# Head outputs packed without denominators, normalised from PSUM, and two small copies moved to the head of an expert tile

**Profile.** The page is one execution under the profiler, slowest core; times in us unless marked ns, Lnnn a source line. Parts: engine busy times, 40 slices in busy tenths (PEclk is TensorE's granted clock), DMA queues, the critical chain, the costliest instruction groups (busy, mean ns, idle before and its releaser), DMA issues. The chain is left out here.

```text
span 2237.8 us, 42888 instructions
## 1 busy us (share of the span) xinstructions
PE 1724.0 (77%) x13667; PEld 1461.6 (65%) x13668; DVE 1075.3 (48%) x3011; ACT 814.4 (36%) x1533; POOL 725.9 (32%) x626
## 2 busy tenths in 40 slices
PE   3788888888767377773678878888847399999997
PEld 2677777777556355553466656666535289999997
DVE  3554454543256423334545545455236645555553
ACT  2243443433356311111244444344323144444443
POOL 4121121110057555554111111111038654444442
PEclk9798998988879789996789889899865599999998
DMA  4323323322032246653433233232062223334422
GB/s 113 101 78 83 100 76 83 95 63 73 7 120 97 92 100 111 107 101 76 122 88 94 76 93 85 73 91 78 10 212 76 76 64 76 79 80 107 90 40 40
DMA packets 166673, 191.73 MB, mean 86 GB/s; under 512 B 15442, under 2 KB 146868, under 8 KB 166324
## 3 DMA queue, kind: packets, MB, share of 16 engines
q1 hardware_dynamic: 135092, 149.69, 23.4%
q0 software_dynamic: 28416, 40.03, 9.9%
q10 hardware_dynamic: 3072, 0.79, 0.2%
HBM read 113.73 MB, written 75.67 MB: 85 GB/s over the span
## 5 line engine op out<-in xcount | busy, mean ns | idle before, releaser
L653 ACT ACTIVATE a_probs<-a_scores_t 128x384 f32<-128x384 f32 (+1 forms) x512 | 270.1, 545 | 433.3 <-PE a_scores_t L814 225.4
L557 DVE TENSOR_REDUCE a_row_max<-a_scores 128x2 f32<-128x512 f32 x256 | 170.9, 686 | 170.6 <-PE a_scores L799 168.9
L419 POOL TENSOR_TENSOR a_rest<-a_qk,a_parts 128x1024 f32<-128x1024 f32 x32 | 67.9, 2123 | 433.6 <-ACT a_parts L590 433.6
L1767 ACT ACTIVATE e_h<-e_h,t_up_bias 128x256 f32<-128x256 f32 x272 | 110.5, 444 | 231.6 <-PE e_h L1803 229.4
L1685 POOL DMA_INDIRECT out_rows<-e_y,e_token x68 | 111.0, 1632 | 249.6 <-DVE e_y L1741 229.6
L554 DVE TENSOR_REDUCE a_row_max<-a_scores 128x1 f32<-128x128 f32 x256 | 73.0, 285 | 197.5 <-PE a_scores L796 196.3
L1818 PE MATMUL e_y_bank<-e_down_hi,e_hidden_hi 128*128 128x256 f32 x544 | 160.3, 295 | 3.5 <-DVE e_hidden_lo L1714 2.2
L1803 PE MATMUL e_h<-e_xs_hi,e_up_hi 128*128 128x256 f32 x544 | 155.8, 286 | 1.7 <-DVE e_xs_lo L1706 1.7
L1818 PE MATMUL e_y_bank<-e_down_hi,e_hidden_lo 128*128 128x256 f32 x544 | 156.1, 287 | 1.1 <-issue 1.1
L1818 PE MATMUL e_y_bank<-e_down_lo,e_hidden_hi 128*128 128x256 f32 x544 | 156.0, 287 | 1.1 <-issue 1.1
L1803 PE MATMUL e_h<-e_xs_lo,e_up_hi 128*128 128x256 f32 x544 | 155.1, 285 | 0.0
(11 more groups left out here) (264 smaller groups left out, 4861.4 us busy)
## 6 DMA issues: line engine op xcount, KB each, us to landing
parts_dram<-a_parts SPq DMA_DIRECT2D x32, 768.0 KB, 4.1
e_xs_rows<-routed_rows_dram SPq DMA_DIRECT2D x76, 258.0 KB
a_q_stack<-parts_dram SPq DMA_DIRECT2D x64, 192.0 KB
a_k_stack<-parts_dram SPq DMA_DIRECT2D x64, 192.0 KB
a_ctx_rows<-in_ctx SPq DMA_DIRECT2D x32, 256.0 KB, 11.1
a_q_stack<-parts_dram SPq DMA_DIRECT2D x64, 128.0 KB
a_k_stack<-parts_dram SPq DMA_DIRECT2D x64, 128.0 KB
t_up<-in_L_ffn_W SPq DMA_DIRECT2D x8, 1024.0 KB
```

The source lines that it names most:

```text
L557: nc.vector.reduce_max(row_max[:, :, h], bank[:].rearrange("p (c t) -> p c t", c=TC), AX_X).then_inc(maxed, 1)
L653: nc.scalar.activation(probs[h % NP][:, 0:width], scores_t[h % 2][:, 0:width], ACT.Exp).then_inc(probs_ready, 1)
L1767: nc.scalar.activation(out, h_bank[g][:, at:at + TS], act_func, bias=routed.up_bias[:, bass.ds(e * FC + fc, 1)]).then_inc(hidden_ready, 1)
```

**Old kernel.**

| | before |
|---|---|
| time, median of 3 (lowest to highest) | 2246.43 us (2243.81 to 2247.08) |
| the profiled execution's own time; its span | 2239.55 us; 2237.8 us |
| TensorE busy | 1724.0 us, 77% |
| VectorE, ScalarE, GpSimd busy | 1075.3, 814.4, 725.9 us |
| TensorE busy of 200 us, 300 to 500 us (attention 0) | 170.66 us, granted clock 0.90 |
| the same, 1300 to 1500 us (attention 1) | 163.78 us, granted clock 0.90 |
| TensorE busy of 40 us, 920 to 960 us (experts 0) | 28.75 us, DMA share 0.63 |
| TensorE busy of 437 us, 1800 to 2237 us (mostly experts 1) | 408.48 us, granted clock 0.97 |

**Task.**

```python
probs = jax.nn.softmax(scores, axis=-1)
out = jnp.einsum('bhst,bhtd->bhsd', probs, vh)
out = out.transpose(0, 2, 1, 3).reshape(Bq, Sq, HIDDEN_F)
return out @ Wo.T + bo
...
x = x + jnp.tanh(g_xattn[0]) * _L0_xattn_ref(_layernorm(x), ctx, ctx, ...)
x = x + jnp.tanh(g_ffn[0]) * _L0_ffn_ref(_layernorm(x), ...)
x = x + jnp.tanh(g_xattn[1]) * _L1_xattn_ref(_layernorm(x), ctx, ctx, mask, ...)
x = x + jnp.tanh(g_ffn[1]) * _L1_ffn_ref(_layernorm(x), ...)
```

**Change tried.** Three edits. In P.V, each head's V block is 32 wide with zeros in one half, so that two heads share one strip, and a second set of matmuls, with ones in place of V, writes the denominators, each repeated over the 16 rows of its head, into the other half of the same bank. `wo_rows` and `heads_t` are packed to match, and the output projection has 2 blocks of 128 rows in place of 4. `pick_dens`, `spread_recips`, `copy_mixed` and the widening copy go; VectorE inverts the denominators straight from PSUM in four blocks of 128x128 and multiplies from PSUM. In an expert tile, the copies of weight and token move from behind `turn_out` to the head of the step.

```diff
             def step(i):
-                if i.has(-1):
-
-                    b, p = i.at(-1), i.par(-1)
-                    dve.wait_ge(den_picked, b + 1)
-                    nc.vector.reciprocal(den_recip[:].rearrange("p c h -> p (c h)"), stage[1][:, 0:TC * H]).then_inc(recip_done, 1)
                 if i.has(2):
                     evac_k(i)
-                def divide():
...
+                def invert_dens(d, m, part):
+                    b = i.at(d)
+                    cols = slice(part * P, part * P + P)
+                    dve.wait_ge(pv_done, b * GROUPS + (m + 1) * 2)
+                    nc.vector.reciprocal(den_recip[:, m, cols], pv[m][:, S + part * P:S + part * P + P]).then_inc(recip_done, 1)
+
+                def divide(d, m):
+                    b, p = i.at(d), i.par(d)
                     need(dve, o_done, b - 1)
...
+                    dve.wait_ge(recip_done, (b * KC + m + 1) * TC)
+                    nc.vector.tensor_tensor(heads_t[p][:, m, :], pv[m][:, 0:S], den_recip[:, m, :], ALU.mult).then_inc(heads_t_ready, 1)
...
                 if i.has(-1):
-                    between |= {2: divide, 5: update_x}
+                    between |= {0: lambda: invert_dens(-1, 1, 0), 1: lambda: invert_dens(-1, 1, 1), 2: lambda: divide(-1, 1), 5: update_x}
                 if i.has(1):
                     between |= {7: evac_v}
+                if i.has(0):
+                    between |= {14: lambda: invert_dens(0, 0, 0), 15: lambda: (invert_dens(0, 0, 1), divide(0, 0))}
...
-            def copy_mixed(i, n):
...
-            def pick_dens(i):
...
-            def spread_recips(i):
...
             def project_heads(i):
+                need(pe, max_t_ready, i.upto(0))
+                need(pe, v_ready, i.upto(0))
+                need(pe, x_updated, i.at(-1))
                 pe.wait_ge(heads_t_ready, i.at(-1) * 2 + 2)
                 for c in range(TC):
-                    for g in range(GROUPS):
...
+                    for m in range(KC):
+                        last = nc.tensor.matmul(stage[1][:, c * D:(c + 1) * D], heads_t[i.par(-1)][:, m, c * P:(c + 1) * P], wo_t[:, m, :],
+                                                start=(m == 0), stop=(m == KC - 1))
...
-                bank, at = pv[g // PER_BANK], g % PER_BANK * S
-                for t in range(TC):
...
+                bank, half = pv[g // 2], g % 2
+                own = PAD * (1 - half)
+                for what in range(2):
+                    for t in range(TC):
+
+                        first, col = (t * P, t * S) if causal else (0, t * S)
+                        for n in range(GH):
+                            h = g * GH + n
+                            at = own + (t * H + h) * VW
+                            rows = v_pad[p][:, at:at + VW] if what == 0 else ones_pad[:, own:own + VW]
+                            last = nc.tensor.matmul(bank[n * VW:(n + 1) * VW, what * S + first:what * S + S], rows,
+                                                    probs[h % NP][:, col:col + S - first], start=(half == 0 and what == 0 and t == 0),
+                                                    stop=(half == 1 and what == 1 and t == TC - 1), tile_position=(0, n * VW))
...
             def step(i):
                 t, p = i.at(0), i.par(0)
                 e = expert_of(dve, t)
+                dve.wait_ge(xs_loaded[p], 16 * (i.half(0) + 1))
+                need(dve, y_sent[p], i.half(0) * SENT)
+                nc.vector.tensor_copy(weight[p][:], xs_rows[p][:, :, D])
+                nc.vector.tensor_copy(token[p][:], xs_rows[p][:, :, D + 1]).then_inc(meta_ready, 1)
                 if split:
                     cut_hidden(t)
                 if i.has(1):
                     turn_out(i.at(1), i.par(1))
-                dve.wait_ge(xs_loaded[p], 16 * (i.half(0) + 1))
-                need(dve, y_sent[p], i.half(0) * SENT)
-                nc.vector.tensor_copy(weight[p][:], xs_rows[p][:, :, D])
-                nc.vector.tensor_copy(token[p][:], xs_rows[p][:, :, D + 1]).then_inc(meta_ready, 1)
```

More of the change, by code:

```diff
@@ L167, in attention_phase @@
     NP = 2 * GH
+    PAD = VW - HD
     gate_col = layer
@@ L205, in attention_phase @@
         k_stack = pair("k_stack", [P, H, S], BF16)
-        v_ones = pair("v_ones", [P, TC, H, VW])
+        v_pad = pair("v_pad", [P, PAD + TC * H * VW])
+        ones_pad = sb("ones_pad", [P, PAD + HD + PAD])
         row_max = sb("row_max", [P, TC, H])
@@ L211, in attention_phase @@
         probs = [sb(f"probs{n}", [P, 512]) for n in range(NP)]
[L212 to L218, removed]
+        wo_rows = sb("wo_rows", [P, KC, KC, GH, 2, HD])
+        wo_t = sb("wo_t", [P, KC, D])
+        den_recip = sb("den_recip", [P, KC, S])
+        heads_t = pair("heads_t", [P, KC, S])
         if causal:
@@ L246, in attention_phase @@
         bo_gated = sem("bo_gated")
-        wo_cleared = sem("wo_cleared")
         wo_spread = sem("wo_spread")
@@ L287, in attention_phase @@
         pv_done = sem("pv_done")
-        mixed_ready = sem("mixed_ready")
         recip_done = sem("recip_done")
-        recip_copied = sem("recip_copied")
-        den_picked = sem("den_picked")
-        recip_spread = sem("recip_spread")
         heads_t_ready = sem("heads_t_ready")
@@ L299, in attention_phase @@
         N_CONSTS = 3 if causal else 1
-        N_READY = 5
+        N_READY = 8
         FIRST, LAST, HEAD, TAIL = -3, B, 5, 7
@@ L369, in _ @@
             nc.gpsimd.memset(eps[:], LN_EPS)
[L370 to L375, removed]
             nc.gpsimd.memset(minus_half[:], -0.5).then_inc(consts_step, 1)
@@ L429, in _ @@
             for n in range(2):
-                nc.vector.memset(v_ones[n][:], 1.0).then_inc(consts_ready, 1)
+                nc.vector.memset(v_pad[n][:], 0.0).then_inc(consts_ready, 1)
                 nc.vector.memset(k_stack[n][STACK:P, :, :], 1.0).then_inc(consts_ready, 1)
+            for at, value in ((0, 0.0), (PAD, 1.0), (PAD + HD, 0.0)):
+                nc.vector.memset(ones_pad[:, at:at + HD], value).then_inc(consts_ready, 1)
             dve.wait_ge(consts_ready, N_READY)
@@ L458, in ln_apply @@
                 last.then_inc(xn_ready, 1)
-            dve.wait_ge(wo_cleared, 2)
             dve.wait_ge(w_loaded, 64)
             for c in range(KC):
-                last = nc.vector.tensor_copy(wo_rows[:, c, :, 0:HD], w_rows[:, 3, c, :].rearrange("p (h w) -> p h w", w=HD))
+                for m in range(KC):
+                    src = w_rows[:, 3, c, m * P:(m + 1) * P].rearrange("p (half n d) -> p half n d", half=2, d=HD)
+                    for half in range(2):
+                        last = nc.vector.tensor_copy(wo_rows[:, c, m, :, half, :], src[:, half])
             last.then_inc(wo_spread, 1)
@@ L492, in step @@
             def step(i):
-                if i.has(-1):
-                    b, p = i.at(-1), i.par(-1)
-                    dve.wait_ge(den_picked, b + 1)
-                    nc.vector.reciprocal(den_recip[:].rearrange("p c h -> p (c h)"), stage[1][:, 0:TC * H]).then_inc(recip_done, 1)
                 if i.has(2):
                     evac_k(i)
-                def divide():
-                    b, p = i.at(-1), i.par(-1)
-                    need(dve, o_done, b - 1)
[L503 to L507, removed]
+                def invert_dens(d, m, part):
[5 more added lines that the diff above has]
+                    b, p = i.at(d), i.par(d)
+                    need(dve, o_done, b - 1)
+                    dve.wait_ge(recip_done, (b * KC + m + 1) * TC)
+                    nc.vector.tensor_tensor(heads_t[p][:, m, :], pv[m][:, 0:S], den_recip[:, m, :], ALU.mult).then_inc(heads_t_ready, 1)
                 def update_x():
@@ L522, in evac_v @@
                     need(dve, pv_done, (b - 1) * GROUPS)
-                    out = v_ones[p][:].rearrange("p c h w -> p (c h) w")[:, :, 0:HD]
+                    out = v_pad[p][:, PAD:].rearrange("p (n w) -> p n w", w=VW)[:, :, 0:HD]
                     src = stage[1][:].rearrange("p (n w) -> p n w", w=HD)
@@ L580, in _ @@
                 nc.scalar.activation(w_view(w_t[0], n), stage_view(n), ACT.Copy).then_inc(w_hi_done, 1)
-            for n in range(GROUPS // 2):
-                act.wait_ge(w_turned, 4 + n)
-                nc.scalar.activation(wo_t[:, 2 * n:2 * n + 2].rearrange("p g d -> p (g d)"), stage[(3 + n) % 2][:], ACT.Copy).then_inc(wo_ready, 1)
+            act.wait_ge(w_turned, 4)
+            nc.scalar.activation(wo_t[:].rearrange("p m d -> p (m d)"), stage[1][:], ACT.Copy).then_inc(wo_ready, 1)
             def cut_hi(i):
@@ L630, in step @@
                                       max_t[p][j * H:(j + 1) * H, :]).then_inc(max_stacked[p], 16)
[L631 to L637, removed]
                 between = {}
-                if i.has(0):
-                    between |= {12: lambda: copy_mixed(i, 0), 15: lambda: copy_mixed(i, 1)}
                 if i.has(2):
@@ L669, in _ @@
             pe.wait_ge(wo_spread, 1)
```

(41 more changed lines are left out.)

**Outcome.** The kernel now needs 4.0% less time.

| | before | after |
|---|---|---|
| median, first comparison | 2245.12 us | 2154.78 us (2149.82 to 2156.6) |
| ratio, 95% interval | | 0.960 (0.9572 to 0.9628) |
| span of the profiled execution | 2237.8 us | 2148.1 us |
| TensorE busy | 1724.0 us | 1621.7 us |
| VectorE, ScalarE busy | 1075.3, 814.4 us | 1132.3, 743.4 us |

The change made the kernel 90 us faster, 4.0%. To see where, the two traces are cut at the first instruction of each stage: the first layer-norm statistics of a routing stage, the first turn of routed rows of an expert stage, and the issue of the first weight DMA of attention 1.

The account below looks back on a forecast made before the run. TensorE was taken to bound attention, and the row load's round trip experts 0. From 2246 us, 70 (attention), 40 (experts 0) and 2 (prologue) were subtracted, giving 2134 us, range 2085 to 2185 us.

Parts of the forecast that it names:

- Attention, forecast 70 us: Attention, 32 batches: net 112 us less TensorE work, part becoming wait, and 3 us a batch more on VectorE; 70 us gained.
- 112 us of TensorE work: Attention: 236 us of denominator, spreading and projection matmuls removed, about 124 us added by doubled P.V; net 112 us.
- The matmuls that picked the denominators: Attention, just before the wait for the stacks: much of their 1.9 us a batch becomes wait when they go.
- the stack loads: Attention step boundary: the picking matmuls stand just before the wait for the stacks, which takes up much of their saving.
- The reciprocals, estimated at 0.9 us: Attention, VectorE: four 128x128 reciprocals a batch replace one of 128x32, 0.9 us each, 3 us a batch more.
- The 2 us for fewer transposes in the prologue: Prologue: fewer transposes save 2 us.
- the projection "in full": Attention head loop: the halved output projection falls from 120.9 to about 60 us, and all of that saving shows.
- Experts 0, forecast 40 us: Experts 0: row load issued about 2 us earlier, so the wait before the turn nearly goes in 38 tiles; 40 us.
- the landing of the scatter of two tiles before: Experts 0: the scatter's landing now gates the moved copies, a limit allowed for within the 40 us gain.
- Experts 1, forecast 0 to 3 us: Experts 1: TensorE is already busy 93% of the stage, so the moved copies gain nothing to 3 us.
- The way to the slower side: Attention: reciprocals of some 2 us make VectorE hold head loop and maxima, 250 us over 32 batches, about 2340 us; slower 0.04.

**Why the prediction was right, and where its terms were off.**

**Main cause.** The kernel is 90 us faster (2245.12 to 2154.78 us, 4.0%) because TensorE has less to do in attention, where it sets the pace: it was busy 954.0 us of the two attention stages before and 866.6 us after. With the attention edit alone the kernel took 2180.49 us against 2238.29 before, about 56 us of gain; the copies moved in the expert tiles bring the rest, 13.9 us in experts 0 and 18.3 us in experts 1. Forecast were 2134 us (2085 to 2185): the direction and the range hold, the gain was forecast 22 us too large.

**Attention, forecast 70 us, measured 54 us by stages (38.5 and 15.7).** The single prices were read well: matmuls of 61.6 + 113.6 us gone, P.V twice its 124 us. Net, 112 us of TensorE work were to go. The two attention stages (length; TensorE, weight loads, VectorE, ScalarE and GpSimd busy; granted clock, DMA share, GB/s), before:

```profile
0.00:619.20 619.20, 484.72 (x5111) 422.15 (x5112) 271.52 (x812) 221.00 (x408) 115.80 (x119) 0.88 0.29 80
1028.70:1644.10 615.40, 469.31 (x3577) 352.32 (x3577) 297.78 (x589) 243.01 (x410) 94.08 (x93) 0.85 0.29 80
```

and after:

```profile
0.00:580.70 580.70, 426.82 (x5491) 359.74 (x5492) 310.69 (x870) 185.78 (x360) 114.67 (x116) 0.92 0.31 85
973.90:1573.60 599.70, 439.77 (x3957) 295.56 (x3957) 338.06 (x645) 207.10 (x361) 92.97 (x90) 0.83 0.29 82
```

TensorE's busy time fell by 87.4 us and not by 112; its idle time grew by 33.2 us, less than the 42 us between that 112 and the 70 forecast. So the mis-sized term is the work removed. Two steps stand as argued. The matmuls that picked the denominators, 61.6 us, were expected to turn mostly into waiting, and they did: putting 59 us of such matmuls back cost 8.6 us in the attention stages, because they run while TensorE must wait for the DMA of the row maxima, whose time from issue to use was 6.1 to 6.3 us at a step boundary of attention 0, with these matmuls or without. The forecast named the stack loads as that wait; it was the DMA of the maxima, whose wait grew from 45 to 130 us, while the wait for the k stack fell from 76 to 36. When the three DMAs of the maxima were merged into one, which landed later, 40 us more of this wait made the attention stages 44 us longer, so this DMA is now the bound of the step boundary. The reciprocals, estimated at 0.9 us, took 945 ns; leaving them out shortened attention 1 by 12.8 us, and attention 0 by 1.9, which is within the spread between traces. The 2 us for fewer transposes in the prologue did not show: the first DMA of the maxima was issued at 74.2 us before and at 75.7 after.

**The step that failed in attention: the projection "in full".** It was to fall from 120.9 to about 60 us and fell to 84.9. The number of matmuls halved, but in attention 1 their median went from 379 to 634 ns. The windows of the kernel after, in 2 us pieces around the projection at 1316.68 us, with the same columns:

```profile
1305.00:1307.00 2.00, 1.36 (x12) 1.22 (x12) 0.46 (x2) 0.86 (x2) 0.00 (x0) 1.00 0.36 88
1307.00:1309.00 2.00, 0.72 (x7) 0.39 (x5) 1.48 (x3) 0.00 (x0) 0.00 (x0) 1.00 0.83 254
1309.00:1311.00 2.00, 0.00 (x0) 0.00 (x0) 0.68 (x1) 0.00 (x0) 0.00 (x0) 0.81 0.17 51
1311.00:1313.00 2.00, 0.38 (x2) 0.28 (x3) 0.00 (x0) 0.00 (x0) 0.00 (x0) 0.50 0.13 46
1313.00:1315.00 2.00, 2.00 (x12) 1.42 (x10) 1.31 (x2) 1.48 (x3) 0.00 (x0) 0.50 0.04 15
1315.00:1317.00 2.00, 1.94 (x9) 1.11 (x8) 2.00 (x5) 1.72 (x4) 1.26 (x1) 0.50 0.00 0
1317.00:1319.00 2.00, 2.00 (x6) 1.53 (x6) 0.31 (x1) 0.52 (x1) 0.86 (x1) 0.50 0.00 0
1319.00:1321.00 2.00, 2.00 (x12) 1.18 (x14) 0.30 (x1) 0.08 (x1) 0.00 (x0) 0.63 0.00 0
1321.00:1323.00 2.00, 2.00 (x35) 1.08 (x28) 1.05 (x2) 1.47 (x2) 0.46 (x1) 1.00 0.00 0
```

and its timeline at the same place:

```profile
1305.97 1.86 ACTq L614 DMA_DIRECT2D a_q_stack<-a_max_t  x3
...
1312.62 0.61 PE L767 MATMUL a_scores_t<-a_q_stack,a_k_stack 101*128 101x256 bf16 x2 [4.90 <-DMA a_q_stack<-a_max_t]
...
1316.68 3.62 PE L711 MATMUL a_stage<-a_wo_t,a_heads_t 128*128 128x256 f32 x8
```

While TensorE waited 4.90 us for the DMA, the granted clock went from 1.00 to 0.50, from 2.4 to 1.2 GHz, and it stayed there until about 1320 us, over the first scores and the whole projection. The Trainium skill, "TensorE: Matmul & The Clock Gate", in "What's actually happening", has these two levels, with the half rate as the default and activity releasing it; the windows agree, 1.00 ahead of the wait and 0.50 behind it.

The half-speed stretch itself is not new. Each step of the kernel before has one too, but it ends ahead of the projection:

```profile
1301.00:1303.00 2.00, 0.33 (x2) 0.28 (x3) 0.36 (x1) 0.00 (x0) 0.00 (x0) 0.54 0.15 55
...
1307.00:1309.00 2.00, 1.95 (x14) 1.30 (x14) 1.00 (x2) 0.70 (x2) 0.90 (x1) 0.75 0.01 5
1309.00:1311.00 2.00, 1.42 (x9) 1.04 (x8) 2.00 (x4) 0.98 (x2) 0.00 (x0) 1.00 0.00 0
```

```profile
1309.94 3.72 PE L761 MATMUL a_stage<-a_wo_t,a_heads_t 128*128 128x256 f32 x16 [0.58 <-DVE a_heads_t L506]
```

What is new is that in attention 1 the projection falls into it: its median was above 600 ns in 11 of 16 steps, before in one. That the longer wait is the reason is not shown. With the 59 us of matmuls put back into the wait, TensorE waited less and the projection still ran at half speed:

```profile
1286.61 0.39 PE L773 MATMUL a_scores_t<-a_q_stack,a_k_stack 101*128 101x256 bf16 x2 [2.73 <-DMA a_q_stack<-a_max_t]
...
1290.25 3.62 PE L717 MATMUL a_stage<-a_wo_t,a_heads_t 128*128 128x256 f32 x8
```

In attention 0 most waits were 4 to 5 us long and the median stayed at 379 ns, and with the reciprocals left out it was 380 ns in attention 1 at much the same wait (66 us, 67 in the kernel after). What places the stretch stays open. Over a whole stage the clock did not only lose: it went from 0.88 to 0.92 in attention 0 and from 0.85 to 0.83 in attention 1.

**Experts 0, forecast 40 us, measured 13.9.** The reasoning was that the copies, once at the head of the tile, no longer wait for the next tile's rows, so that two loads overlap. It also said that the landing of the scatter of two tiles before would now gate the copies, and this step failed: the wait was sized far too small. VectorE waited for that landing 78.6 us in 35 tiles, and so turned rows came late: TensorE's wait for the row load fell from 79.4 to 48.9 us, but it now waited 11.2 us for VectorE's copy of the turned rows, 0.9 before. There was also less to take than the 113.5 us that the forecast set its 40 against: that sum is over both expert stages, and of the 79.4 us in experts 0 25.5 lie ahead of the first turn. With weight and token copied at the head into a buffer of their own, without that wait, the stage took 210.8 us, 36.9 less than the 247.7 before, close to the 40 forecast. And with the copies at the head but the load let go behind the turn, it took 237.9 us, 4.1 more than after: so having the load at the head brought only 4.1 us of the 13.9. The other 9.8 us stay open. The two small copies had left the chain from turn to load there, but the load also went out sooner behind the turn than in the kernel before (a median of 1.9 us behind its start in place of 2.4), and the two were not tried apart.

**Experts 1, forecast 0 to 3 us, measured 18.3.** The step that failed: TensorE was busy 93% of the stage, so next to nothing was expected. But its waits for the routed rows, before and after (total, times, longest), were

```profile
PE e_turned L1781 <- DMA e_xs_rows<-routed_rows_dram: 34.1, 7, 23.1
```

```profile
PE e_turned L1735 <- DMA e_xs_rows<-routed_rows_dram: 23.0, 1, 23.0
```

The longest lies ahead of the first turn and stayed; the other six, 11.0 us, went. Over the stage TensorE's idle time fell by 12 us and its busy time by 6 (420.5 to 414.3 us, for the same matmuls), part of that with the clock: three stretches of 50 us in the middle of the stage have a granted clock of 0.97 before, and after it is 1.00 in all of them. The six waits had one source. At each change of expert GpSimd subtracts twice for 5.2 us, and VectorE's copy of the weights, 128x2, stood in that time and took up to 7.0 us, ending when GpSimd did; with it the row load came late and the next turn waited (1.77 us in the row of before). At the head of the tile the copies never meet GpSimd: all 34 together fell from 44.5 to 6.0 us. Two runs show that this is the place of the copies and not the time of the load. With the load early and the copies of weight and token left behind the turn the stage took 452.5 us, as the 453.1 before; with the copies at the head and the load behind the turn it took 434.9, as the 434.8 after. The Trainium skill, "SBUF — State Buffer", in "Who interferes with whom", says that VectorE's copies and `tensor_scalar` can run in a mode that takes the port pair shared with GpSimd, an exclusive lock for a whole instruction; the trace agrees, the 6.56 us copy ended with GpSimd's subtraction, and operations that read PSUM beside it took their 0.68 us.

**The way to the slower side** supposed reciprocals of some 2 us; at 945 ns it did not come about.

Together: 18 us less than forecast in attention with its prologue, 26 less in experts 0, 15 to 18 more in experts 1, and 3 more from the routing stages. That the whole missed by only 22 us, well inside the range, is luck in part: the gain in experts 1, which was not foreseen, makes up for half of what failed in the other two.

**What to carry to other kernels.**

Work taken from the bounding engine pays only where that engine would not have waited anyway: look in the timeline for what runs between a DMA's issue and the first instruction that needs it, and count it near zero. Look also at which instructions run in the half-speed stretch of each step: the projection took 3.62 us in it for 8 matmul records where it took 3.72 us for 16 outside. When an operation moves, ask what it met in its old place as well as what it waited for: a tiny SBUF copy on VectorE beside a long GpSimd operation can take as long as that one. And when a wait for one thing is moved ahead, the next one in line (here the scatter's landing) takes its place; splitting the copy that needs it from the copy that doesn't brought 36.9 us in experts 0 in place of 13.9, though in experts 1 it put the small copies back beside GpSimd and lost that stage's gain.

**What the runs showed of the hardware that was not expected.**

- A VectorE copy of 128x2 fp32, SBUF to SBUF, median 0.16 us, took up to 7.0 us beside GpSimd's 128x2048 subtractions.
- One DMA of 24 KB from 48 partitions into 3 came to use 7.5 us after its issue, three of 8 KB from 16 partitions into one, issued over 1.86 us, 6.65 us after the first; over 32 steps the wait grew by 40 us.
- Each attention step, in both kernels, has a stretch at a granted clock of 0.50 that begins about the step boundary and reaches into the work behind it: about 1301 to 1308 us before (wait 2.04 us), 1310 to 1320 us after (wait 4.90 us).
- A VectorE reciprocal of 128x128 fp32 from PSUM took 945 ns, of 128x32 358 ns: about 6.1 ns for each further element a partition, where the copy of 128x512 from PSUM took 0.69 us in all.
